# Order of the block-diagonal keys, a query copy and the low parts of the stacked keys on VectorE

**Trace summary.** One profiled execution on the slowest core, in us unless ns is written; L12 is line 12 of the kernel. 1 busy time (PEld: TensorE's weight loads), 2 busy tenths in 40 slices (PEclk: granted clock), 3 DMA queues, 4 the chain that ended last, 5 costly groups with the idle time before them and its releaser, 6 DMA issues.

```text
span 181.0 us, 3409 instructions; the slowest of 8 cores (178.9 to 181.0 us)
## 1 busy us (share of the span) xinstructions
PE 145.2 (80%) x1264; PEld 122.7 (68%) x1264; DVE 137.9 (76%) x284; ACT 95.3 (53%) x195; POOL 110.7 (61%) x108
## 2 busy tenths in 40 slices
PE   0059000699997889999999997999998999999882
PEld 0059000699996879999999997875435585888730
DVE  4599989999999816967527699786798866655673
ACT  5999939999955237646204433426616330111550
POOL 5499999099999921999916980362497249001100
PEclk9999999999999999999999999999999999999995
DMA  4889000000000000188765789823820000000006
GB/s 59 251 179 326 5 2 2 0 5 4 0 4 0 4 0 4 21 227 227 224 221 151 208 223 211 175 103 82 206 62 4 0 0 0 0 4 0 2 0 232
DMA packets 8736, 15.49 MB, mean 86 GB/s; under 512 B 3024, under 2 KB 4304, under 8 KB 8720
## 3 DMA queue, kind: packets, MB, share of 16 engines
q1 hardware_dynamic: 8720, 15.27, 31.4%
HBM read 11.08 MB, written 1.05 MB: 67 GB/s over the span
## 4 chain that ended last, share of the span: by engine, by line
PE 55%; POOL 13%; DVE 7%; ACT 6%; issue 4%; DVEq 0%; ACTq 0%; POOLq 0%
PE bank L1143 8%; PE bank L1135 4%; PE bank L1292 4%; PE bank L1167 4%; PE bank L1169 4%; PE bank L1168 4%; PE bank L1293 4%; PE bank L1294 4%; POOL e_im L472 3%; POOL e_im L474 3%; POOL e_re L470 3%; POOL e_re L469 3%; PE bank L1113 3%; PE bank L1268 2%; PE bank L1311 2%
## 5 line engine op out<-in xcount | busy, mean ns | idle before, releaser
L376 POOL TENSOR_TENSOR w_lo<-raw,w_hi 128x1024 fp32r<-128x1024 f32 x16 | 37.7, 2378 | 15.0 <-ACT w_hi L616 14.9
L1113 PE MATMUL bank<-g_re,e_re 64*128 64x128 f32 (+1 forms) x256 | 27.1, 287 | 17.3 <-DVE g_im L814 15.2
L1113 PEld LDWEIGHTS bank<-g_re,e_re 64*128 64x128 f32 x256 | 21.3, 199 | 18.0 <-issue 15.4
L1113 PE MATMUL bank<-g_im,e_im 64*128 64x128 f32 (+1 forms) x256 | 26.5, 281 | 0.0
L1113 PEld LDWEIGHTS bank<-g_im,e_im 64*128 64x128 f32 x256 | 21.2, 197 | 0.0
L833 DVE BATCH_NORM_STATS2 bst<-bank 128x6 f32<-128x512 f32 x20 | 12.9, 689 | 9.4 <-PE bank L1135 8.6
L616 ACT ACTIVATE w_hi<-raw 128x1024 fp32r<-128x1024 f32 x16 | 16.5, 1053 | 4.8 <-DMA raw<-w_q 4.8
L1167 PE MATMUL bank<-xt_hi,w_hi 128*128 128x256 f32 x64 | 18.8, 294 | 0.0
L1168 PE MATMUL bank<-xt_lo,w_hi 128*128 128x256 f32 x64 | 18.1, 283 | 0.0
L1169 PE MATMUL bank<-xt_hi,w_lo 128*128 128x256 f32 x64 | 18.1, 282 | 0.0
L504 POOL TENSOR_SCALAR_AFFINE_SELECT p_t<-p_t 128x1024 f32<-128x1024 f32 x8 | 8.7, 1092 | 13.2 <-ACT p_t L672 13.2
(11 more groups left out here) (185 smaller groups left out, 399.1 us busy)
## 6 DMA issues: line engine op xcount, KB each, us to landing
raw<-w_q SPq DMA_DIRECT2D x8, 512.0 KB, 5.7
raw<-w_out SPq DMA_DIRECT2D x8, 512.0 KB, 4.9
q_stack<-q_hi SPq DMA_DIRECT2D x16, 128.0 KB, 2.8
q_stack<-q_lo SPq DMA_DIRECT2D x8, 128.0 KB, 2.7
out<-h SPq DMA_DIRECT2D x4, 256.0 KB, 2.1
c_all<-c_in SPq DMA_DIRECT2D x1, 640.0 KB, 7.4
wkv<-w_kv SPq DMA_DIRECT2D x1, 512.0 KB, 8.6
bo_all<-bo SPq DMA_DIRECT2D x1, 512.0 KB, 4.0
```

The source lines that it names most:

```text
L376: ops.tensor_tensor(w_lo[:, n % KD, :], raw[n % SLOTS][:, :], w_hi[:, n % KD, :].bitcast(F32), ALU.subtract)\
L1113: ins = mm(bank[u * 2 + h][:, cols], e1[c % E1_BUFS][rows, i, :], gt[u][rows, cols], start=first, stop=not first, skip_group_check=True)
```

**Starting point.**

| what | value |
|---|---|
| median of 3 runs | 185.43 us |
| the 3 runs | 185.43, 197.35, 183.6 us |
| profiled execution, its own time | 182.68 us |
| span of its slowest core (core 1) | 181.0 us |
| spans of the 8 cores | 178.9 to 181.0 us |
| PE busy | 145.2 us, 80% |
| DVE busy | 137.9 us, 76% |
| POOL busy | 110.7 us, 61% |
| ACT busy | 95.3 us, 53% |

**Computes.**

```python
q = jnp.dot(x, Wq).reshape(b, t, H, HD).transpose(0, 2, 1, 3)          # H = 32 heads, HD = 32
kv = jnp.dot(x, Wkv).reshape(b, t, G, 2, HD).transpose(2, 3, 0, 1, 4)  # G = 8 groups
k = jnp.broadcast_to(k[:, :, None], (G, b, REP, t, HD)).reshape(b, H, t, HD)
scores = jnp.einsum('bhqd,bhkd->bhqk', q, k)
scores = jnp.where(causal[None, None], -jnp.inf, scores)
weights = jax.nn.softmax(scores * (1.0 / HD ** 0.5), axis=-1)
ctx = jnp.einsum('bhqk,bhkd->bhqd', weights, v)
return jnp.dot(ctx.transpose(0, 2, 1, 3).reshape(b, t, d), Wo) + bo
```

**Patch.** On VectorE, the two `k_bd` blocks of the second half of the groups are made directly behind those of the first half. The copies of the fourth query (`copy_bf(REP - 1)`) and the three `keys_low` that stood between the halves now follow all four blocks. Nothing else differs: the operations, their number and their shapes are the same.

```diff
             copy_bf(2)
             dve.wait_ge(keys_turned, len(UNITS))
-            for b in range(NB):
-                key_block(0, b)
+            for gg in range(GG):
+                for b in range(NB):
+                    key_block(gg, b)
             copy_bf(REP - 1)
             for n in range(len(UNITS) - 1):
                 keys_low(n)
-            for b in range(NB):
-                key_block(1, b)
             queries_bf(REP)
             keys_low(len(UNITS) - 1)
```

**After the run.** Run time went down by 0.71%.

| what | before | after |
|---|---|---|
| median, 14 runs each | 183.82 us | 182.25 us |
| lowest run | 182.91 us | 181.17 us |
| ratio after to before | | 0.9929, 95% interval 0.9903 to 0.9955 |
| profiled execution, its own time | 182.68 us | 183.38 us |
| spans of the 8 cores | 178.9 to 181.0 us | 177.7 to 181.4 us |

The kernel is faster by 0.7% (0.45 to 0.97%), which of 183.82 us is 1.3 us (0.8 to 1.8 us). It is clear of the noise. The ratio and its interval leave out executions in which one die ran at a lower clock.

A forecast was written before the change was run, and what follows sets the result against it. TensorE was taken to bound the kernel, nearly always busy from the projections to the end. Removing its wait gave -1.2 us, so 184.2 us from the median, placed at 183.8 us for lower executions; range 181.9 to 185.6 us.

The forecast's parts named there:

- The claim that the blocks would be ready in time, so that the wait goes whole: Before the fourth unit's transposes: last block ends near 110.5 us, 1.6 us before TensorE asks; the 1.2 us wait goes.
- The sum of -1.2 us: Whole kernel: the removed wait before the fourth unit's transposes, with no new wait or delay counted against it, -1.2 us.
- TensorE's moment of being ready: Before the fourth unit's transposes: TensorE stood ready at 113.31 - 1.21 = 112.10 us.
- The claim that the moved low parts make no new wait, by 0.4 us: Third row tile: TensorE asks for the third low part at 113.6 us; it ends near 113.2 us, moved back 1.3 us.
- The claim that VectorE follows without adding delay: Fourth low part: VectorE had 1.09 us idle before it, and ScalarE makes the stacked keys earlier, so no delay is added.
- The claim that TensorE carries the gain to the end: From the transposes to the end: TensorE has no slack behind it and carries the -1.2 us through.
- The danger named, weight loads that land too late: Last two output weight loads, issued near 114.1 us instead of 112.83: if 5 us late, near 188 us; slower by over 2%, chance 0.03.
- The time of 183.8 us: Whole kernel: 184.2 us from the median, placed at 183.8 us because other executions lie lower; within 2%, chance 0.93.

**Why the prediction was right.**

**The main cause.** Before, TensorE had to start the transposes of the fourth unit's stacked keys into bank 2, and could not until VectorE had read bank 2 for the last two block-diagonal keys, which stood behind a query copy and three low parts. The profile gave that wait 1.21 us. After the change the wait is gone, and the first score tile, 10 us later, starts 1.38 us sooner (13.95 instead of 15.33 us after the start of the first of the four blocks on VectorE, from which the times below are counted too). Two runs show it as the cause, and not only as something that went along. With the new order kept, but the transposes made to wait for the third low part too, a wait of 1.09 us stood in that place, the score tile came at 15.20 us and the ratio to the kernel before was 1.0019 (0.9982 to 1.0056). With the copy alone moved behind the blocks, the blocks ended 0.66 us sooner than before, and so did the score tile start (14.67 us).

**The claim that the blocks would be ready in time, so that the wait goes whole:** right. They ended 1.49 us before TensorE started the transposes. With the copy left in place and only the low parts behind the blocks, they still ended 0.83 us before, and the gain was whole (0.9907, 0.9876 to 0.9939).

**The sum of -1.2 us:** right in mechanism, short by some 0.15 us in size. Measured were 1.37 us at the transposes and 1.3 us (0.8 to 1.8 us) at the time (0.9929 of 183.82 us); it is the start times in the traces, not the kernel's time, that resolve 0.15 us. The term that was mis-sized is TensorE's moment of being ready, read as 113.31 - 1.21 = 112.10 us, the end of the last matmul. The timeline of TensorE before, whose next row is the transposes at 113.31 us, shows what that end is worth:

```profile
111.70 0.28 PE L1168 MATMUL bank<-xt_lo,w_hi 128*128 128x256 f32 x1
111.83 0.28 PE L1169 MATMUL bank<-xt_hi,w_lo 128*128 128x256 f32 x1
```

Each row lasts 0.28 us but the next starts after 0.12 or 0.13. TensorE could have started the transposes at 111.83 + 0.12 = 111.95 us, as it did after the change, so the wait cost 113.31 - 111.95 = 1.36 us and not 1.21. The Trainium skill says of the profile, in "Perfetto Trace Analysis", section "Tensor Engine Instruction (MATMUL, LD_WEIGHTS)", that the end of a TensorE row is estimated from the instruction's size and not observed. In "TensorE: Matmul & The Clock Gate", "Step-by-step: what each phase is for", it says that the drain of one matmul overlaps the fill of the next. This trace agrees with both: rows of 0.28 us at a distance of 0.12 us.

**The claim that the moved low parts make no new wait, by 0.4 us:** right, with a smaller margin. The third low part ended at 111.85 us on core 1. The three row tiles follow the transposes, which start at 110.75 us, by 0.44 us and then at a distance of 0.43 us, so the third starts at 110.75 + 0.44 + 2 x 0.43 = 112.05 us: 0.2 us to spare. Two terms had been counted to a modelled end, TensorE's moment of being ready (0.15 us too late) and the transposes (0.61 instead of 0.44 us). Against that the low part ended some 0.15 us sooner than forecast: it moved back by 1.19 us (5.07 us after the first block instead of 3.88) and not by 1.3.

**The claim that VectorE follows without adding delay:** right, and it mattered more than the prediction said. It was named as a thing that would not disturb. With VectorE's old order, and the wait filled with row tiles on TensorE, the score tile came only 0.54 us sooner, because the first row maxima came no sooner and TensorE waited for them at the eighth row tile (0.52 us by the profile, 0.67 us from start to start). With the change the same transposes also let VectorE's fourth low part start 1.08 us sooner (5.54 us after the first block instead of 6.62), and the gain is whole.

**The claim that TensorE carries the gain to the end:** right. From the first score tile to the end it was 57.52 us before (72.85 - 15.33) and 57.63 us after (71.58 - 13.95), medians of the cores. ScalarE's last operation, 6 us before the end, started 1.37 to 1.41 us sooner on six cores (67.31 to 67.35 us after the first block, then 65.92 to 65.95), so the gain is whole up to there. On cores 0 and 6 it started at 66.12 and 66.78 us; a late load took part of their gain, as told below.

**The danger named, weight loads that land too late:** it did not make the kernel slower, but the 8 us allowed for the two loads (1 MB) to land were not safe. The loads of the output weight were issued 5.74 to 5.89 us after the first block, against 4.85 to 5.86 before, so up to 0.9 us later and not 1.3, while ScalarE wants the first of them 1.37 us sooner. The price was worked out wrongly: a load late by more than the gain of 1.2 us would have made the kernel slower, not one late by 5 us; and 5 us on top of 183.8 us are 188.8 us, where near 188 was forecast. On core 6 of the profiled execution the first load was late. The chain that ended last, on that core (start, duration, what):

```profile
113.27 9.05 DMA raw<-w_out
122.41 1.06 ACT w_hi L616
123.47 0.50 ACT p_t L672
124.00 0.50 PE bank L1248
```

The load took 9.05 us, and ScalarE idled for it:

```profile
122.41 1.06 ACT L616 ACTIVATE w_hi<-raw 128x1024 fp32r<-128x1024 f32 x1 [0.73 <-DMA raw<-w_out]
123.37 1.07 ACT L672 ACTIVATE p_t<-bank 128x512 f32<-128x512 f32 x2
124.00 0.50 PE L1248 MATMUL bank<-q_stack,k_stack 96*128 96x512 f32 x1 [0.94 <-ACT p_t L672]
```

ScalarE started this copy 15.03 us after the first block on core 6, 14.36 us on core 0 and 14.20 us on the others: core 6 was 0.83 us behind (0.73 us of it idle for the load) and core 0 0.16 us. On core 0 the first load was issued 5.78 us after the first block and took 8.5 us, so it landed at 14.28 us, late as well. Neither core made it up. ScalarE's last operation started 0.84 us later on core 6 than on core 1 (66.78 and 65.94 us).

Core 6 ended 74.02 us after its first block, 2.44 us behind the median core. The rest of its lag, some 1.6 us, arose in the last four matmuls of the kernel, shown for core 1 and then for core 6:

```profile
172.88 1.99 PE L1320 MATMUL bank<-eb_one,w_aug_t 65*128 65x512 f32 x4 [0.36 <-ACT w_aug_t L692]
```

```profile
174.31 3.78 PE L1320 MATMUL bank<-eb_one,w_aug_t 65*128 65x512 f32 x4 [0.36 <-ACT w_aug_t L692]
```

The granted clock differed, as the busy times by stretch show for core 1 and then core 6 (stretch, length, busy time of PE, PEld, DVE, ACT, POOL, then granted clock, DMA share, GB/s):

```profile
173.00:175.00 2.00, 1.86 (x4) 0.55 (x4) 1.75 (x4) 1.05 (x2) 0.00 (x0) 1.00 0.41 157
```

```profile
175.00:177.00 2.00, 2.00 (x3) 0.68 (x2) 0.91 (x2) 0.48 (x1) 0.00 (x0) 0.50 0.67 259
```

Core 1 ran these matmuls at a granted clock of 1.00, which is the 2.4 GHz level, and core 6 at 0.50, the 1.2 GHz level, which cost it 3.78 - 1.99 = 1.79 us. The kernel before has the same on its core 7, where the four took 2.77 us against 2.19 us on its core 1. So this part is not peculiar to the new order; why the clock fell sooner on one core than on another is not shown.

In the kernel with the copy left in place no core waited for such a load, but one came within 0.24 us (issued at 113.34 us, landed after 8.0 us, wanted at 121.58 us). With the copy alone moved behind all blocks the loads were issued 2 us later still, at 7.80 to 7.84 us, and no core waited for them in its profiled execution, where none took more than 5.7 us to land. So the moved copy is not shown to be at fault or free of it: two cores lost time in the one execution in which a first load took 8.5 us or more from an issue near 5.8 us.

**The time of 183.8 us:** inside the range of 181.9 to 185.6 us, 1.55 us above the measured 182.25. Most of that is the base. The sum started from three executions with a median of 185.43 us; over 14 the kernel before has 183.82 us, and 183.82 - 1.2 would have given 182.6. The forecast time is thus what the kernel before takes, and being inside a range of 3.7 us says little by itself; the wait, its size and where it stood are what the runs bear out.

**What to carry to other kernels.**

Where a buffer is used again, move what reads it last ahead of work on the same engine that nobody waits for yet. Here it took no operation more and returned the whole wait, since the waiting engine also sets the end. Before counting the gain, list every chain that hangs on the released instruction: filling the wait on TensorE alone gave 0.54 of 1.38 us, since the chain through VectorE stayed. Measure a wait of TensorE from start to start, less the usual distance of its rows (1.36 us here), and not from the end of its last row (1.21 us). And a load that was in time by a microsecond or two has to be looked at again, because everything behind the removed wait asks for its data sooner.

**What the runs showed of the hardware.**

- From the end of the last block on VectorE (111.88 + 1.29 = 113.17 us) to the start of the waiting transposes on TensorE (113.31 us) there were 0.14 us. In the run with the wait put back, it was 111.21 to 111.36 us, 0.15 us.
- The same pair of 512 KB loads took a median of 4.0 to 8.6 us to land on the eight cores of the kernel before and 4.0 to 9.5 us after the change, in one execution each. That spread is several times the gain of the change. The core with 9.5 us is the one on which ScalarE waited for a load.
- The same four matmuls of 512 columns at the end of the kernel took 1.98 us at a granted clock of 1.00 (core 0) and 3.78 us at 0.50 (core 6), in one execution.
